# Tile table in one number, held whole by SyncE; weight halves split behind the routing

### What does this kernel compute?

```python
y = _conv(out, w_proj)
inv = bn_gamma / jnp.sqrt(bn_var + BN_EPS)
y = y * inv[:, None, None] + (bn_beta - bn_mean * inv)[:, None, None]
x = x + y                               # the residual
t = _to_tokens(x); v = _ln_t(t)
probs = _softmax(v @ W_g)
top_w, top_idx = jax.lax.top_k(probs, 2)
h = gelu(v @ w1[e] + b1[e])             # for the experts e of each token
t = t + sum_k(top_w[k] * (h @ w2[e] + b2[e]))
```

### Which lines change?

- Expert and row of a tile become one number, row * 8 + expert, in one table. SyncE reads all 39 numbers into registers once, behind the routing, and takes row and expert from them by division and remainder at each issue. TensorE reads its own expert table as before.
- w1 and w2 have raw buffers of their own. w1 is loaded where w2 was; w2 is loaded after the last key-value product. GpSimd subtracts the first half of w1's row 0 before its fifth band block rather than after.
- All 16 lower halves are made by VectorE after the tables, and w2's upper halves by ScalarE after the transposed gates. SyncE's first weight loads wait for the 8 lower halves of w1.
- ScalarE adds the batch norm's bias to xch; VectorE finds the scale and bias earlier, before its last two evacuations.
- In chunk 0 VectorE computes the layer norm's scale before the indices of the experts.

```diff
@@ -149,7 +149,7 @@
         w2v = w2p[:].rearrange("p (k s h) -> p k s h", s=2, h=C)
-        wraw = sb("wraw", E * F)
+        w1raw = sb("w1raw", E * F)
         b2s = sb("b2s", C)
@@ -161,7 +161,7 @@
         ar_kv.again()
-        gt = ar_kv(NTOK)[0:E]
+        w2raw = ar_kv(E * F)
         rt = sb("rt", 512 + K * NT * E)
@@ -197,6 +197,7 @@
         q1 = ar_x(NTOK)
+        gt = q1[0:E]
         tabf = ar_x(2 * TAB * (E + 1))
@@ -340,7 +341,7 @@
             sp.dma_start(bandf[0][:], band_d[:, 2 * BW:3 * BW]).then_inc(s_band[0], 16)
-            sp.dma_start(wraw[:], w2_d).then_inc(s_w2raw, 16)
+            sp.dma_start(w1raw[:], w1_d).then_inc(s_w1raw, 16)
             sp.wait_ge(s_fw, 2 * CH)
@@ -352,9 +353,8 @@
                 sp.dma_start(row0[0:1, :].rearrange("p (t c) -> p t c", c=C), zeros).then_inc(s_row, 16)
-                sp.wait_ge(s_wl, (i + 1) * E // 2)
-                a = slice(i * E // 2 * F, (i + 1) * E // 2 * F)
-                sp.dma_start(wraw[:, a], w1_d[:, a]).then_inc(s_w1raw[i], 16)
+            sp.wait_ge(s_vk, 8)
+            sp.dma_start(w2raw, w2_d).then_inc(s_w2raw, 16)
             sp.wait_ge(s_tz, 12)
@@ -364,40 +364,36 @@
             held = []
-
-            def load_tables(t):
-
-                held[:] = zip(*(nc.values_load_multi_w_load_instructions(
-                    tab[0:1, t:t + U], engines=[mybir.EngineType.SP], min_val=0, max_val=top,
-                    skip_runtime_bounds_check_because="the tables hold experts and rows of tiles only")[1]
-                    for tab, top in ((etab, E - 1), (rtab, DUMMY + (SPARE - 1) * P))))
-
-
-            load_tables(0)
-            sp.wait_ge(s_wl, 2 * E)
+            for t in range(0, TILES, LOADED):
+                held.extend(nc.values_load_multi_w_load_instructions(
+                    rtab[0:1, t:min(t + LOADED, TILES)], engines=[mybir.EngineType.SP], min_val=0, max_val=(DUMMY + (SPARE - 1) * P) * E + E - 1,
+                    skip_runtime_bounds_check_because="the table holds rows of tiles and experts only")[1])
+
+            def load_rows(t):
+
+                sp.dma_start(xs[t % U], rows_d[bass.ds(held[t] // E, P), :]).then_inc(s_xl[t % U], 16)
+
+            def load_w1(t):
+
+                sp.dma_start(w1t[t % U], w1p[:, bass.ds(held[t] % E * (2 * F), 2 * F)]).then_inc(s_w1t[t % U], 16)
+
+            sp.wait_ge(s_wl, E)
             sp.wait_ge(s_q1, CH)
-            for u in range(XB):
-                sp.dma_start(w1t[u], w1p[:, bass.ds(held[u][0] * (2 * F), 2 * F)]).then_inc(s_w1t[u], 16)
+            for t in range(XB):
+                load_w1(t)
             sp.wait_ge(s_fill, 16 * (E + 1))
             sp.wait_ge(s_sc, 16 * K * NT)
-            for u in range(U):
-                sp.dma_start(xs[u], rows_d[bass.ds(held[u][1], P), :]).then_inc(s_xl[u], 16)
-            for u in range(XB, U):
-                sp.dma_start(w1t[u], w1p[:, bass.ds(held[u][0] * (2 * F), 2 * F)]).then_inc(s_w1t[u], 16)
-
-            def load(t, u):
-                expert, row = held[u]
-
+            for t in range(U):
+                load_rows(t)
+            for t in range(XB, U):
+                load_w1(t)
+
+            for t in range(U, TILES):
                 sp.wait_ge(s_fT, t - U + 1)
                 sp.wait_ge(s_meta, t - U + 1)
-                sp.dma_start(xs[u], rows_d[bass.ds(row, P), :]).then_inc(s_xl[u], 16)
+                load_rows(t)
                 sp.wait_ge(s_L1, t - U + 1)
-                sp.dma_start(w1t[u], w1p[:, bass.ds(expert * (2 * F), 2 * F)]).then_inc(s_w1t[u], 16)
-
-            for t in range(U, TILES):
-                if t % U == 0:
-                    load_tables(t)
-                load(t, t % U)
+                load_w1(t)
             load_results(sp, 0)
@@ -426,18 +422,18 @@
                 pool.wait_ge(s_row, 32 * (2 * k // E + 1))
-                pool.wait_ge(s_w1raw[2 * k // E], 16)
+                pool.wait_ge(s_w1raw, 16)
                 a = slice(k * F, (k + 1) * F)
-                nc.gpsimd.tensor_tensor(wraw[:, a], wraw[:, a], row0[:, k % 4 * F:(k % 4 + 1) * F], ALU.subtract).then_inc(s_w1s, 1)
+                nc.gpsimd.tensor_tensor(w1raw[:, a], w1raw[:, a], row0[:, k % 4 * F:(k % 4 + 1) * F], ALU.subtract).then_inc(s_w1s, 1)
             pool.wait_ge(s_xn[0], 2)
...
             toeplitz(3)
-            toeplitz(4)
             for k in range(E // 2):
                 w1_less_row(k)
+            toeplitz(4)
             toeplitz(5)
@@ -534,12 +530,12 @@
                     act.wait_ge(s_w2raw, 16)
-                copy(w2v[:, k * FB:(k + 1) * FB, 0], wraw[:, k * F:(k + 1) * F].rearrange("p (k h) -> p k h", h=C), S).then_inc(s_wh, 1)
+                copy(w2v[:, k * FB:(k + 1) * FB, 0], w2raw[:, k * F:(k + 1) * F].rearrange("p (k h) -> p k h", h=C), S).then_inc(s_wh, 1)
             def w1_hi(k):
                 act.wait_ge(s_w1s, k + 1)
-                copy(w1v[:, k, 0], wraw[:, k * F:(k + 1) * F], S).then_inc(s_wh, 1)
+                copy(w1v[:, k, 0], w1raw[:, k * F:(k + 1) * F], S).then_inc(s_wh, 1)
             for half in range(2):
@@ -562,13 +558,14 @@
             nc.scalar.dma_start(xch, x_ch).then_inc(s_xch, 16)
-            for k in range(E):
-                w2_hi(k)
             kv1_out(0)
...
                 w1_hi(k)
+            root(slice(NT, SC), s_bnr, 1, s_bnd)
             kv1_out(1)
-            root(slice(NT, SC), s_bnr, 1, s_bnd)
+            act.wait_ge(s_bns, 1)
+            act.wait_ge(s_xch, 16)
+            nc.scalar.activation(xch, xch, ACT.Identity, bias=bns[:, 1:2]).then_inc(s_xcb, 1)
             for k in range(E // 2, E):
@@ -612,6 +609,8 @@
                 copy(gt[:, c * CN:(c + 1) * CN], ps[6 + c % 2][0:E, :]).then_inc(s_gc, 1)
+            for k in range(E):
+                w2_hi(k)
             def x_hi_ffn(t, b):
@@ -740,14 +739,14 @@
             def w2_lo(k):
+                dve.wait_ge(s_wh, E + k + 1)
+                v.scalar_tensor_tensor(w2v[:, k * FB:(k + 1) * FB, 1], w2raw[:, k * F:(k + 1) * F].rearrange("p (k h) -> p k h", h=C), S,
+                                       w2v[:, k * FB:(k + 1) * FB, 0], ALU.mult, ALU.subtract).then_inc(s_wl, 1)
+
+            def w1_lo(k):
+
                 dve.wait_ge(s_wh, k + 1)
-                v.scalar_tensor_tensor(w2v[:, k * FB:(k + 1) * FB, 1], wraw[:, k * F:(k + 1) * F].rearrange("p (k h) -> p k h", h=C), S,
-                                       w2v[:, k * FB:(k + 1) * FB, 0], ALU.mult, ALU.subtract).then_inc(s_wl, 1)
-
-            def w1_lo(k):
-
-                dve.wait_ge(s_wh, E + k + 1)
-                v.scalar_tensor_tensor(w1v[:, k, 1], wraw[:, k * F:(k + 1) * F], S, w1v[:, k, 0], ALU.mult, ALU.subtract).then_inc(s_wl, 1)
+                v.scalar_tensor_tensor(w1v[:, k, 1], w1raw[:, k * F:(k + 1) * F], S, w1v[:, k, 0], ALU.mult, ALU.subtract).then_inc(s_wl, 1)
             def divide(out, numerator, reciprocal):
@@ -799,11 +798,7 @@
             back1(4)
-            for k in range(E // 2):
-                w2_lo(k)
             back1(5)
-            for k in range(E // 2, E):
-                w2_lo(k)
             v.memset(goes[:], 0.0).then_inc(s_half, 1)
@@ -819,27 +814,20 @@
             norm0(3)
-            for k in range(E // 2):
-                w1_lo(k)
-
-            for k in range(K):
-                v.memset(rr[k][:, :, 0], 1.0)
-                v.tensor_copy(rr[k][:, :, C + 1].bitcast(U32), const("ids")[:, k * NT:(k + 1) * NT].bitcast(U32))
-            dve.wait_ge(s_th[3], 2)
-            for n in range(4):
-                mask(1, n)
-
             dve.wait_ge(s_bn, 32)
...
             link(v.tensor_tensor(bns[:, 1:2], bns[:, 0:1], bn[:, 2:3], ALU.mult))
-            link(v.tensor_tensor(bns[:, 1:2], bn[:, 1:2], bns[:, 1:2], ALU.subtract))
-            dve.wait_ge(s_xch, 16)
-            link(v.tensor_scalar(xch, xch, bns[:, 1:2], None, ALU.add))
+            v.tensor_tensor(bns[:, 1:2], bn[:, 1:2], bns[:, 1:2], ALU.subtract).then_inc(s_bns, 1)
+
+            for k in range(K):
+                v.memset(rr[k][:, :, 0], 1.0)
+                v.tensor_copy(rr[k][:, :, C + 1].bitcast(U32), const("ids")[:, k * NT:(k + 1) * NT].bitcast(U32))
             back1(10)
-            for k in range(E // 2, E):
-                w1_lo(k)
+            dve.wait_ge(s_th[3], 2)
+            for n in range(4):
+                mask(1, n)
             back1(11)
@@ -857,6 +845,8 @@
                 dve.wait_ge(s_pj, c + 1)
+                if c == 0:
+                    dve.wait_ge(s_xcb, 1)
                 a = slice(c * CN, (c + 1) * CN)
@@ -868,6 +858,8 @@
                 v.tensor_tensor(gdv, v8v, v8v[:, :, 0:1].broadcast_to([P, CT, E]), ALU.subtract).then_inc(s_gd, 1)
+                if c == 0:
+                    scales(c)
                 for i in range(CT):
@@ -919,7 +911,8 @@
                 choose(c)
-                scales(c)
+                if c:
+                    scales(c)
                 positions(c)
@@ -946,7 +939,10 @@
```

(20 more changed lines are left out.)

### What does the profiler show before the change?

One profiled execution on the slowest core, in us unless ns is written; L12 is line 12 of the kernel. 1 busy time (PEld: TensorE's weight loads), 2 busy tenths in 40 slices (PEclk: granted clock), 3 DMA queues, 4 the chain that ended last, 5 costly groups with the idle time before them and its releaser, 6 DMA issues.

```text
span 267.1 us, 5828 instructions
## 1 busy us (share of the span) xinstructions
PE 198.3 (74%) x1869; PEld 173.4 (65%) x1869; DVE 188.7 (71%) x536; ACT 109.0 (41%) x241; POOL 153.6 (57%) x181
## 2 busy tenths in 40 slices
PE   0597999999969999398665050198897879889763
PEld 0344979998869999286443020097887879778562
DVE  3889979769998597987987920057786768875043
ACT  1473063603012033234897630066665657565000
POOL 3089930396989790000577777306787759776340
PEclk9999899999997999769987566559999999999757
DMA  6900058400134400000011136247686585751193
GB/s 178 363 0 1 2 199 373 158 0 4 26 132 159 158 4 0 10 2 0 31 50 52 59 99 199 63 146 227 192 277 194 188 283 180 243 180 44 60 324 116
DMA packets 22156, 33.24 MB, mean 124 GB/s; under 512 B 3400, under 2 KB 14192, under 8 KB 21344
## 3 DMA queue, kind: packets, MB, share of 16 engines
q1 hardware_dynamic: 17600, 26.10, 29.4%
q0 software_dynamic: 2272, 4.69, 5.4%
q10 hardware_dynamic: 2256, 2.10, 2.4%
HBM read 16.91 MB, written 6.73 MB: 89 GB/s over the span
## 4 chain that ended last, share of the span: by engine, by line
PE 33%; DVE 22%; SPq 16%; issue 9%; DMA 9%; POOL 6%; ACT 3%; ACTq 0%; POOLq 0%; DVEq 0%
PE ps L1058 15%; SPq L395 7%; SPq L393 5%; POOL expert_rows L450 5%; PE ps L1011 4%; DMA ar_t<-expert_rows 4%; DVE w2p L744 4%; SPq L370 4%; PE ps L1085 2%; PE ps L1299 2%; DVE ar_ln L739 2%; PE ps L1111 2%; DMA ar_ln<-in_x_tok 2%; DMA ar_qf<-rank_rows 2%; DVE ar_u L715 2%
## 5 line engine op out<-in xcount | busy, mean ns | idle before, releaser
L319 POOL TENSOR_TENSOR ar_t<-bandf,pwt 128x640 f32<-128x640 f32 (+1 forms) x48 | 53.2, 1149 | 30.2 <-PE ps L1058 18.2
L1058 PE MATMUL ps<-ar_x,ar_t 128*128 128x128 f32 (+2 forms) x480 | 58.6, 283 | 2.7 <-DVE ar_x L721 1.9
L1058 PEld LDWEIGHTS ps<-ar_x,ar_t 128*128 128x128 f32 x480 | 57.7, 200 | 4.4 <-issue 4.4
L450 POOL DMA_INDIRECT expert_rows<-ar_t,rt x32 | 31.2, 974 | 38.6 <-ACT ar_t L595 30.0
L463 POOL DMA_INDIRECT rank_rows<-ar_t x39 | 38.3, 981 | 23.2 <-ACT ar_t L488 12.1
L1011 PE MATMUL ps<-ar_ln 128*128 128x128 f16 x468 | 34.5, 226 | 0.0
L1011 PEld LDWEIGHTS ps<-ar_ln 128*128 128x128 f16 x468 | 31.2, 102 | 0.5
L1231 PE MATMUL ps<-cst,ar_t 128*128 128x128 f32 x39 | 12.3, 317 | 23.7 <-DMA ar_t<-expert_rows 23.6
L972 DVE SCALAR_TENSOR_TENSOR ar_t<-ar_t 128x512 f16<-128x512 f32 x39 | 27.0, 692 | 1.3
L964 DVE SCALAR_TENSOR_TENSOR ar_ln<-ps,ar_ln 128x128 f16<-128x128 f32 x39 | 11.1, 286 | 23.0 <-ACT ar_ln L488 21.3
L488 ACT ACTIVATE ar_kv<-ps 128x512 f32<-128x512 f32 (+1 forms) x20 | 11.2, 596 | 39.6 <-PE ps L1073 22.0
(11 more groups left out here) (136 smaller groups left out, 343.1 us busy)
## 6 DMA issues: line engine op xcount, KB each, us to landing
ar_ln<-w1p SPq DMA_DIRECT2D x39, 256.0 KB, 2.7
ar_t<-expert_rows SPq DMA_DIRECT2D x39, 65.0 KB, 2.4
wraw<-in_w SPq DMA_DIRECT2D x1, 2048.0 KB, 8.4
ar_qf<-in_w1r SPq DMA_DIRECT2D x2, 1024.0 KB, 5.3
wraw<-in_w SPq DMA_DIRECT2D x2, 1024.0 KB, 5.4
bandf<-in_band SPq DMA_DIRECT2D x3, 640.0 KB, 7.0
ar_ln<-in_x_tok SPq DMA_DIRECT2D x4, 256.0 KB, 4.4
ar_u<-in_x_ch ACTq DMA_DIRECT2D x1, 1024.0 KB, 4.7
```

The source lines that it names most:

```text
L319: ins = engine.tensor_tensor(out[:, o, g0:g1], band, w.unsqueeze(2).unsqueeze(3).broadcast_to(shape), ALU.mult)
L450: pool.indirect_dma_start(rows_d, bass.IndirectOffsetOnAxis(ap=posu[:, r * NT + t:r * NT + t + 1], axis=0), rr[r][:, t, :], None).then_inc ...
L1058: ins = mm_(out[:, :, y0:y1], th[h % 2][:, at:at + P], xpv[ty][:, :, g, y0 + dy:y1 + dy], start=dy == 2, stop=dy == 1)
```

### How fast was the old version?

| | before |
|---|---|
| time, median of 3 runs | 267.83 us (265.95 to 269.49) |
| the profiled execution's own time, and its span | 268.96 us, 267.1 us |
| TensorE busy | 198.3 us (74%) |
| VectorE busy | 188.7 us (71%) |
| GpSimd busy | 153.6 us (57%) |
| ScalarE busy | 109.0 us (41%) |
| chain that ended last | PE 33%, DVE 22%, SyncE's DMA queue 16%, DMA 9%, POOL 6% |
| mean granted TensorE clock | 0.886 of full speed |

### Faster or slower?

Run time went down by 4.0%.

The changed kernel takes 257.78 us (median of 4 runs, 255.75 to 259.89) where the kernel before, on the same chip, takes 268.08 us. The ratio is 0.960, with a 95% interval of 0.949 to 0.970. It leaves out the slow run of 259.89 us, which is the profiled one.

The account below looks back on a forecast made before the run. The prediction took VectorE to lead before the routing, GpSimd's back-to-back scatters to follow, and SyncE to lead the expert loop. Its terms, 5.2 - 1 + 4.5 = 8.7 us less, took 267.8 to 259.1 us; range 253 to 265.

Parts of the forecast that it names:

- the three places: Before the routed rows' scatters 5.2 us gained, behind the routing 1 us lost, in the expert loop 4.5 us gained.
- The 3.2 us: Expert loop: SyncE's reload of two tables costs 1.77 + 1.41 us, 3.2 us per six tiles or 0.53 per tile.
- The term of the sum: Expert loop: without reloads 1.75 us a tile after 1.90, so 0.15 us on about 30 tiles, 4.5 us.
- The pace without reloads: Expert loop: SyncE would need 1.37 us a tile, TensorE is busy 1.58, GpSimd 1.3 plus gaps; 1.75 expected.
- The lower halves before the routing: w2's lower halves hold evacuations back while TensorE idles 0.7, then 2.0 us, of 7.0 each; 2.5 us credited.
- The bias, three of w1's halves, and the scales: Before the routing: 2.2 of 3.2 us credited for addition and halves, about 0.5 us for scales ahead of indices.
- The end of the routed rows' scatters moves with their start: GpSimd's 32 scatters follow back to back, 128.7 to 168.4 us, so their end comes 5.2 us earlier too.
- I expect them to be hidden, with 1 us lost.: Behind the routing: 16 lower halves, 39 register loads and w2's load run beside 40 us of scatters; 1 us lost.
- The strongest way to a slower end: Halves and loads outlast scatters, first tile 6 us later, loop 1.95 us a tile: 271 us; slower by over 2%: 0.04.

### Why the prediction came out right, and which terms were off

The forecast was 259.1 us, from 5.2 us gained before the routed rows' scatters, 1 us lost behind them and 4.5 us gained in the expert loop. Measured were 257.78 us, 10.3 us less than before. The direction and the three places were right. The loss was put too low and the gain in the loop too low, and these errors partly cancelled.

**The main cause: SyncE's reloads were the pace of the expert loop.** It was predicted that the loop is led by SyncE, which spends 3.2 us per six tiles on reading two tables into registers. That SyncE leads was right. With the table change alone the kernel took 261.31 us against 266.81, nothing in front of the loop moved, and the result scatters (GpSimd's writes of the 39 tiles' results) came 1.64 us apart instead of 1.80. With everything but the table change they stayed 1.79 us apart and the kernel took 263.22 us. So 5.5 us of the 10.3 come from the table.

The 3.2 us were too much. That is one reload of the chain; SyncE's loads by line in the kernel before show shorter ones:

```profile
L370 SPq TENSOR_LOAD <-etab x7: 752/909/1987, 161.0 to 232.0; - x7
L370 SPq TENSOR_LOAD <-rtab x7: 835/1101/1412, 161.9 to 232.9; - x7
```

The medians make 2.0 us for both tables, and the six reloads inside the loop took 1.7 to 3.3 us, 2.5 in the mean, or 0.42 us a tile instead of 0.53.

The term of the sum was too small in both its factors. It took 0.15 us a tile (1.90 to 1.75) on about 30 tiles, 4.5 us. Measured were 0.18 us a tile over all 38 gaps, 6.8 us (61.6 us between the first and last result scatter instead of 68.4); with the table change alone it was 6.2 us, and 9.7 us in the fastest execution with the same loop, so the 6.8 us are one value of several. The pace without reloads was an estimate between TensorE's busy 1.58 us a tile and the 1.90 of before; TensorE then ran at 1.46 us a tile from 177 to 196 us, and over the whole loop it was 1.55 to 1.64 us, by execution. The division and remainder cost SyncE no visible time: the median row request took 339 ns, after 382 before.

**The lower halves before the routing.** Each weight is kept as an fp16 upper half and a lower half, which is the rest. It was predicted that w2's lower halves, made by VectorE beside the convolutions, cost 2.5 us, from TensorE's idle time beside them, and not the 10.8 us that VectorE spent on them. The start of the last convolution block moved by 2.8 us. That the two numbers are so close is partly luck, for 2.8 us is a sum of a larger gain and two losses. From TensorE's convolution block at 66 us to the one at 82 us (87 us before) it took 16.3 us instead of 21.3, a gain of 5.0 us. Of that, 2.7 us were TensorE's idle time; most of the rest was the clock, which stood at 0.75 of full speed from 80.5 to 86.5 us, after that idle time, and is 1.00 throughout now (one block took 6.03 us there, and takes 4.64). The window of the kernel before:

```profile
80.50:86.50 6.00, 6.00 (x43) 6.00 (x42) 5.37 (x11) 1.26 (x2) 6.00 (x6) 0.75 0.52 178
```

Two losses were not foreseen. The stretch starts 1.0 us later, counted from the first key-value product; why was not looked into. And behind it TensorE waits 1.3 us longer for ScalarE, first before and then after the change:

```profile
94.15 1.12 PE L1073 MATMUL ps<-cst,ar_ln 128*128 128x128 f32 x8 [0.35 <-ACT ar_kv L488]
```

```profile
90.16 1.12 PE L1071 MATMUL ps<-cst,ar_ln 128*128 128x128 f32 x8 [1.64 <-ACT ar_kv L484]
89.33 0.20 ACT L488 ACTIVATE sm<-sm 128x1 f32<-128x1 f32 x1 [21.08 <-DVE sm L664]
```

ScalarE now computes the batch norm's root in front of the evacuation that TensorE needs, and stands waiting for VectorE's variance until 89.33 us. All four kernels with the new order show this wait of 1.64 or 1.65 us; with the root behind that evacuation, as before, it was 0.35. Nothing else was tried there.

One cause of the lower halves' high price shows in the instructions by line, first before and then after the change:

```profile
L744 DVE SCALAR_TENSOR_TENSOR w2p<-wraw,w2p x8: 679/1754/1755, 65.8 to 76.5; 128x512 f16<-128x512 f32 x8
```

```profile
L743 DVE SCALAR_TENSOR_TENSOR w2p<-ar_kv,w2p x8: 676/680/736, 162.1 to 166.3; 128x512 f16<-128x512 f32 x8
```

The same instruction took 1754 ns beside GpSimd's products for the convolutions and takes 680 ns beside its scatters. In the kernel before, three of w1's lower halves took 1.88 us together at 108.7 us, when GpSimd was idle, so it isn't the data. GpSimd's products were slowed too, first beside the lower halves and then without them:

```profile
65.95 10.11 POOL L319 TENSOR_TENSOR ar_t<-bandf,pwt 128x640 f32<-128x640 f32 x6
81.99 9.88 POOL L319 TENSOR_TENSOR ar_t<-bandf,pwt 128x640 f32<-128x640 f32 x8
```

That is 1.69 us for one against 1.24. The Trainium skill, page "SBUF — State Buffer", section "SBUF: two separate sides", states an exclusive lock on a port pair when VectorE has two SBUF inputs and GpSimd reads SBUF; the trace agrees in that both engines are slowed, but not in that one waits for the whole of the other's instruction: a lower half and a product follow each other every 1.69 us, and one after the other they would need 0.63 + 1.24 = 1.87 us. No run here changed GpSimd's work alone.

**The bias, three of w1's halves, and the scales.** Together 2.7 us were predicted: 2.2 for the bias and the halves, 0.5 for computing the scale before the indices. What follows the last convolution block on TensorE came 2.3 us earlier relative to that block (its wait fell from 4.48 to 2.17 us), as predicted, and with the clock up another 0.6 us followed. Putting the bias back on VectorE, at an earlier place than it had before, moved the first scatter of the routed rows by 0.1 us, so the halves and the new order did it, and not the move to ScalarE. The scale's early place looks like a loss: from the first token statistics to the first routed scatter it was 6.7 us before and 7.0 us in every kernel with the new order. That was not tried alone. In sum the first scatter came 5.3 to 5.4 us earlier in the three executions without the long fall of the clock, for 5.2 predicted, and 3.0 us earlier in the changed kernel's own profile, where the projection ran at 1.2 GHz. That the sum fits so well is luck in part, as said above.

**The end of the routed rows' scatters moves with their start.** Right: the 32 took 39.4 us, after 39.7 before.

**"I expect them to be hidden, with 1 us lost."** This is the step that missed. It said that 16 lower halves, 39 register loads and w2's load, all put behind the routing, run beside the scatters. VectorE's lower halves and SyncE's 39 loads were indeed over in time: SyncE had weights under way at 161.4 us and only waited for the scatters. But TensorE reads 39 experts into its own registers behind the last lower half, and I had not looked at its sequence. Its loads ran from 167.1 us and its first transpose came 4.3 us after the first rows were asked for, instead of 1.9: 2.4 us lost. With the loads put ahead of that wait the gap is 1.9 us and the kernel takes 254.14 us. That the 2.4 us are lost at the loop's entry is shown; how much of them reaches the end, where result scatters lead, stays open between 0.6 and 3.6 us. The lower halves were late because ScalarE makes w2's upper halves only after the transposed gates; VectorE waited 4.7 us for them.

The strongest way to a slower end, lower halves and loads that outlast the scatters by 6 us and a loop of 1.95 us a tile, didn't come; its first half struck the place where 2.4 us were lost, but by other work, TensorE's register loads.

### What carries over to other kernels?

Where a DMA queue leads a loop, count its register loads with its issues: here 2.5 us per six tiles, 15 us in all, were worth 6.8 us over the loop, and all values could be held in registers and read in a stretch where the queue waited anyway. When work is moved behind a wait, list everything in program order behind that wait on every engine, register loads too: they are not counted as busy, and show as "issue" or as idle time of the engine. A pair of engines that slow each other makes moved work cheaper than it was: 16 lower halves took 19 us of VectorE before the routing and 10 us behind it.

### What did the runs show that I had not expected?

- The clock after one and the same short wait of TensorE fell to 1.2 GHz for long in one execution, briefly in another and not at all in two. Only the long fall cost time, 2.3 us up to the first routed scatter. The kernels with the changed start spread over up to 5.8 us between runs (253.53 to 259.35).
- With the reloads gone the loop waits for its own result scatters. Four landings of them stand inside the loop on the chain of the changed kernel, for 5.01, 3.25, 2.86 and 2.81 us, four as well with the table change alone, and none in the kernel before or with everything but the table change. GpSimd takes a new tile's index only when the scatter that used its buffer has landed. Whether more buffers would help was not tried.
- One and the same register load varies inside the loop: SyncE's reads of six experts took 0.75 to 1.99 us in the kernel before. What sets it is not shown.
